# Graph stage of a graph network with experts: block additions three groups of one-hots later, one-hots made four groups ahead

## The chip, the cores and the metric

The kernel runs on one core of a Trainium2 chip. A core has TensorE (matmuls and transposes into PSUM), VectorE, ScalarE, GpSimd and SyncE, each with its own program, and 16 DMA engines. The metric is the device time of one execution in microseconds. Before the change the median of three runs is 1390.24 us (1389.19 to 1390.74).

## The reference

A graph of 6250 nodes with 256 features and 106,250 directed edges (`src`, `dst`, sorted by `dst`; both directions of 50,000 random pairs, and a loop at each node) goes through one graph layer and one layer of experts:

```python
edge_index_t = jnp.stack([src, dst], axis=1)
# graph: out = v @ w0.T + b0, plus for both directions of every edge
#        segment_sum((v @ w1.T + b1)[src], dst), in the first 128 features
x = x + gnn(layernorm(x), edge_index_t, w0_w, w0_b, w1_w, w1_b)
# experts: H = gelu(x @ W1 + b1); the best of 8 by softmax(H @ Wg + bg)
#          gives prob * (H @ Wd[e] + bd[e])
x = x + ffn(layernorm(x)[None], W1, b1, Wg, bg, Wd, bd)[0]
```

The neighbour sum runs in both directions: each node receives the sum over its edges as destination and as source. The change concerns this sum alone.

## The kernel before

The program has three parts: `prepare` (layer norm, the products with w0 and w1, codes' tables), `graph` (the neighbour sum) and `ffn` (routing and experts). Only `graph` is touched.

`graph` builds the matrix of edge counts between nodes and multiplies with it. The 49 tiles of 128 nodes are cut into 17 **bands** of three tiles (384 columns, the last one tile). For a band the counts of all 6272 sources against its 384 destinations are made on the chip: destinations go in windows of 5, and a window's counts are one matmul of two one-hot matrices (edge by source lane, edge by source tile and window column). Four windows are a **quad** (one item of PSUM, 20 quads per full band, 7 in the last), two quads a **batch** of one-hots (10 per full band, 4 in the last, 164 in all). The matrix need be made once: what a band holds for later tiles is written to DRAM (`kept`), and comes back, transposed, as **blocks** of up to four tiles for a later band (band b has 3b tiles of them, that is ceil(3b/4) blocks, 108 in all), to be added to that band's own counts, so that the other direction of the edges is in.

The engines' programs in the stage:

- VectorE: `hot(band, i)` makes batch i's one-hots (L617, L619) in one of `HOTS` buffers; the buffer is free when TensorE has done the batch that used it (`item_ok` of batch b - HOTS). `code(q)` (L225 to L233, nine small instructions) computes a tile of 128 windows' codes; it stands behind the one-hots of batch 1 in ten of the bands. `add(c)` (L628) adds block c to the counts, once ScalarE has read the whole band out of PSUM and the block's fetch has landed. `sum_sources(c - 4)` (L643) follows each addition and waits for TensorE's source product of that block. `sum_band` (L649) and `add_diagonal` (L634) come once per band.
- TensorE: `quad` (L806); `turn_block(c)` (L830) transposes the counts of block c into PSUM once they are added; `to_band` (L815) multiplies them into the destination sums; `to_sources(c - 2)` (L852) multiplies ScalarE's copy of an earlier transposed block into the source sums. The blocks of band b stand between the quads of band b+1: with m blocks over n quads, block k (from 1) behind quad ceil(k n / m) - 1 (`blocks_upto`). `turn_diagonal` (L840) stands behind quad 1, the diagonal's product behind quad 8, the transposes of a code tile (L795) behind quad 3. All items share two halves of `win_ps`; item n waits until ScalarE has read item n-2.
- ScalarE: copies each item out of PSUM in the same order: quads to `counts` (L725, the last piece L729), blocks to `turned_back` (L739), diagonals (L748), codes (L711); then issues the band's store to `kept`.
- SyncE: issues the transposed fetch of block c when block c - 6 is added. GpSimd gathers edge rows for the code tiles.

The order of each engine's program is written out by hand. Before the change VectorE's program puts the additions of the blocks beside the one-hots of the same place: behind `hot(band + 1, i)` stand the additions of a share (i + 1)/n of the band's blocks, rounded up, so that the first addition of a band stands right behind its first one-hots. `sum_band` stands behind the one-hots of batch 2, `add_diagonal` behind those of batch 3.

Of the kernel before, what the change touches and what calls it, by code (L numbers as in the profile page):

```python
# [27 lines left out]
BANDS = -(-SRC_TILES // CT)  # L28
WCOL = SRC_TILES * WIN
QUAD_W = 4  # L30
BATCH_Q = 2
BATCH = QUAD_W * BATCH_Q
PAIR = 2
HOTS = 3
WIN_BAND = 80
WIN_TILES = -(-BANDS * WIN_BAND // P)
WIN_PAD = WIN_TILES * P
# [6 lines left out]
def tiles_in(band):  # L44
    return min(CT, SRC_TILES - band * CT)


def windows_in(band):
    return -(-tiles_in(band) * P // WIN)


def quads_in(band):

    return -(-windows_in(band) // QUAD_W)


def batches_in(band):

    return -(-windows_in(band) // BATCH)
# [3 lines left out]
BATCHES_TO = [sum(batches_in(b) for b in range(n)) for n in range(BANDS + 1)]  # L63
BLOCKS = [(b, t, min(BLOCK, b * CT - t)) for b in range(BANDS) for t in range(0, b * CT, BLOCK)]
BLOCKS_TO = [sum(x[0] < n for x in BLOCKS) for n in range(BANDS + 1)]
assert windows_in(0) <= WIN_BAND
LAG_BACK = 2
LAG_ADD = 4
CODE_AFTER = 3
DIAG_AFTER = 1  # L70
DIAG_USED = 8


def at_tile(band):

    return ((band + 1) * WIN_BAND - 1) // P


def codes_in(band):

    return [] if band + 1 == BANDS else list(range(at_tile(band) + 1, at_tile(band + 1) + 1))


def blocks_upto(band, i):

    n = quads_in(band + 1)
    return BLOCKS_TO[band] + (BLOCKS_TO[band + 1] - BLOCKS_TO[band]) * (i + 1) // n


def number_items():  # L90


    numbers = {}

    def item(*what):
        numbers[what] = len(numbers)

    item("codes", 0)
    for band in range(-1, BANDS):
        c, to = (BLOCKS_TO[band], BLOCKS_TO[band + 1]) if band >= 0 else (0, 0)  # L100
        n = quads_in(band + 1) if band + 1 < BANDS else 0
        if n == 0:
            item("diagonal", band)
        for i in range(n):
            item("quad", band + 1, i)
            if i == CODE_AFTER:
                for q in codes_in(band + 1):
                    item("codes", q)
            if i == DIAG_AFTER and band >= 0:
                item("diagonal", band)  # L110
            while band >= 0 and c < blocks_upto(band, i):
                item("block", c)
                c += 1
        while c < to:
            item("block", c)
            c += 1
    return numbers


ITEMS = number_items()  # L120


def quad_item(band, i):
    return ITEMS["quad", band, i]


def code_item(q):
    return ITEMS["codes", q]


def counted_items(band):

    return ITEMS["quad", band, quads_in(band) - 1] + 1


def batch_item(b):

    band = next(n for n in range(BANDS) if BATCHES_TO[n + 1] > b)
    return quad_item(band, min((b - BATCHES_TO[band]) * BATCH_Q + BATCH_Q, quads_in(band)) - 1)
# [375 lines left out]
def graph(nc, allocators, edge_rows, edges, kept, v1p, unscale, sumT, ident_f, ident_h,  # L515
# [6 lines left out]
    with ExitStack() as ctx:  # L522
        sb, pb, sem = allocators(ctx)
        counts = sb("counts", [P, 2, SRC_TILES, BN], f16)
        src_hot = sb("src_hot", [P, HOTS, BATCH // PAIR, P, PAIR], f16)
        col_hot = sb("col_hot", [P, HOTS, BATCH // PAIR, WCOL, PAIR], f16)
        turned = sb("turned", [P, FETCHED, BLOCK, BN], f16)
# [33 lines left out]
        with nc.Fori(0, n_pass) as taken:  # L561
            with nc.Block() as block:
# [27 lines left out]
                def _(dve):  # L590
# [6 lines left out]
                    def code(q):  # L597
                        per_pass = 32 * len(range(q % RING, WIN_TILES, RING))
                        dve.wait_ge(edge_in[q % RING], dve.snap(taken * per_pass + (q // RING + 1) * 32))
                        if q:  # L600
                            dve.wait_ge(item_ok, code_item(q - 1) + 1)
                        code_tile(nc, q, step, edges, i32, ALU).then_inc(code_ok, 1)

                    def hot(band, i):

                        b = BATCHES_TO[band] + i
                        s, at = b % HOTS, band * WIN_BAND + i * BATCH
                        if b >= HOTS:
                            dve.wait_ge(item_ok, batch_item(b - HOTS) + 1)
                        if i == 0:  # L610
                            dve.wait_ge(item_read, code_item(at_tile(band)) + 1)

                        def each(row, n):
                            return codes[:, row, at:at + BATCH].rearrange("p (g w) -> p g w", w=PAIR).unsqueeze(2).to_broadcast(
                                [P, BATCH // PAIR, n, PAIR])

                        nc.vector.tensor_tensor(src_hot[:, s, :, :, :], lanes1[:, :, :].unsqueeze(1).to_broadcast([P, BATCH // PAIR, P, PAIR]),  # L617
                                                each(0, P), ALU.is_equal)
                        nc.vector.tensor_tensor(col_hot[:, s, :, :, :], cols[:, :, :].unsqueeze(1).to_broadcast([P, BATCH // PAIR, WCOL, PAIR]),  # L619
                                                each(1, WCOL), ALU.is_equal).then_inc(hot_ok, 1)  # L620

                    def add(c):
                        band, t, n = BLOCKS[c]
                        wide = tiles_in(band) * P
                        dve.wait_ge(item_read, counted_items(band))
                        dve.wait_ge(turned_in[c % FETCHED], (c // FETCHED + 1) * 16)
                        v = counts[:, band % 2, t:t + n, 0:wide]
                        nc.vector.tensor_tensor(v, v, turned[:, c % FETCHED, 0:n, 0:wide], ALU.add).then_inc(added, 1)  # L628

                    def add_diagonal(band):  # L630
                        nt = tiles_in(band)
                        dve.wait_ge(item_read, ITEMS["diagonal", band] + 1)
                        v = counts[:, band % 2, band * CT:band * CT + nt, 0:nt * P]
                        nc.vector.tensor_tensor(v, v, diag[:, band % 2, 0:nt, 0:nt * P], ALU.add).then_inc(diag_added, 1)  # L634
# [10 lines left out]
                    def sum_band(band):  # L645
                        wide = tiles_in(band) * P
                        dve.wait_ge(dst_ok, band + 1)
                        v = sumT[:, band * BN:band * BN + wide]
                        nc.vector.scalar_tensor_tensor(v, dst_ps[:, band % 2, 0:wide], unscale[:, 0:1], v, ALU.mult, ALU.add).then_inc(dst_added, 1)  # L649
# [3 lines left out]
                            sum_sources(c - LAG_ADD)  # L653

                    code(0)
                    for i in range(batches_in(0)):
                        hot(0, i)
                        if i == 1:
                            for q in codes_in(0):
                                code(q)  # L660
                    for band in range(BANDS):
                        c, to = BLOCKS_TO[band], BLOCKS_TO[band + 1]
                        n = batches_in(band + 1) if band + 1 < BANDS else 0
                        for i in range(n):
                            hot(band + 1, i)
                            if i == 1:
                                for q in codes_in(band + 1):
                                    code(q)
                            if i == 2 and band:
                                sum_band(band - 1)  # L670
                            if i == 3:
                                add_diagonal(band)
                            upto = BLOCKS_TO[band] + -(-(to - BLOCKS_TO[band]) * (i + 1) // n)
                            while c < upto:
                                add(c)
                                behind(c)
                                c += 1
                        if n == 0:
                            sum_band(band - 1)
                            add_diagonal(band)  # L680
                        while c < to:
                            add(c)
                            behind(c)
                            c += 1
# [22 lines left out]
                def _(act):  # L707
# [25 lines left out]
                    def read_block(c):  # L733
                        band, t, n = BLOCKS[c]
                        nt, at = tiles_in(band), ITEMS["block", c]
                        act.wait_ge(item_ok, at + 1)
# [6 lines left out]
                    def read_diagonal(band):  # L743
                        nt, at = tiles_in(band), ITEMS["diagonal", band]
                        act.wait_ge(item_ok, at + 1)
# [37 lines left out]
                def _(pe):  # L783
# [14 lines left out]
                    def quad(band, i):  # L798
# [5 lines left out]
                        for w in range(min(QUAD_W, windows_in(band) - i * QUAD_W)):  # L804
                            pair, half = (i % BATCH_Q * QUAD_W + w) // PAIR, w % PAIR
                            last = nc.tensor.matmul(win_ps[:, n % 2, w, 0:WCOL], src_hot[:, b % HOTS, pair, :, half],  # L806
                                                    col_hot[:, b % HOTS, pair, :, half], start=True, stop=True)
# [711 lines left out]
```

## Time and profile before

| | |
|---|---|
| median of 3 runs | 1390.24 us |
| profiled execution, its own time | 1388.18 us |
| its span | 1386.4 us |
| busy: TensorE / VectorE / ScalarE / GpSimd | 1158.4 / 811.5 / 636.4 / 191.0 us |
| one-hots (L617 + L619), 164 times | 111.9 + 192.0 us |
| block additions (L628), 108 times | 91.4 us |

The span is what the trace shows from the first to the last instruction; the execution's time lies 1.8 us above it. Busy times overlap between engines. In the waits' view "PE win_ps L806 <- ACT counts L725" means that TensorE stood idle before a matmul of line 806 until ScalarE had finished an instruction of line 725. PE is TensorE's matmuls, PEld its weight loads, ACT ScalarE, DVE VectorE.

### The profile page before, as it was taken

The numbers are of one execution on the slowest core, as the hardware profiler recorded it, in microseconds if no ns is written. First come the engines' busy times: TensorE is split into PE (matmuls) and PEld (weight loads), VectorE is DVE, ScalarE is ACT, GpSimd is POOL, SyncE is SP. The second block draws the span as 40 slices with busy tenths as digits, with TensorE's granted clock in tenths as the row PEclk, the third lists the DMA queues.
The fourth block names the chain that finished last, engine by engine and source line by source line (L and its number), as shares of the span: only waits on it lengthen the run. The fifth ranks groups of instructions, "written<-read, shape, count | busy, mean of one in ns | idle before, by whom it ended". The sixth has DMA issues, their size and how long they took to land. (4 is left out here: it accounts for less than half of the span.)

```text
span 1386.4 us, 19322 instructions
## 1 busy us (share of the span) xinstructions
PE 1158.4 (84%) x7143; PEld 773.9 (56%) x7143; DVE 811.5 (59%) x1473; ACT 636.4 (46%) x754; POOL 191.0 (14%) x185
## 2 busy tenths in 40 slices
PE   3895667778888888888899399999999279999996
PEld 1562334445555555555566245555555268888885
DVE  6884988878877766776766434334332843333332
ACT  0231888777776666766655044444543001111110
POOL 2356010000000000000000000000000044444421
PEclk8897899999999999999999699999999689999998
DMA  6123477645664443543342436555332156555520
GB/s 227 47 91 104 153 240 212 159 129 138 149 132 109 109 109 69 109 97 85 83 87 46 156 122 212 185 210 197 118 132 116 46 219 217 182 183 166 183 88 13
DMA packets 255114, 188.09 MB, mean 136 GB/s; under 512 B 154147, under 2 KB 238372, under 8 KB 254896
## 3 DMA queue, kind: packets, MB, share of 16 engines
q1 hardware_dynamic: 191600, 100.36, 26.6%
q0 software_dynamic: 11984, 46.72, 9.8%
q10 hardware_dynamic: 51440, 39.79, 8.7%
q8 instruction: 60, 0.98, 0.3%
q14 instruction: 30, 0.25, 0.1%
HBM read 65.61 MB, written 85.20 MB: 109 GB/s over the span
## 5 line engine op out<-in xcount | busy, mean ns | idle before, releaser
L725 ACT CAST counts<-win_ps 128x980 f16<-128x980 f32 (+1 forms) x311 | 285.8, 978 | 151.0 <-PE win_ps L806 150.8
L806 PE MATMUL win_ps<-col_hot,src_hot 128*128 128x245 f16 x1258 | 185.5, 280 | 58.2 <-ACT counts L725 45.1
L1479 PE MATMUL down<-wd,HT 128*128 x896 | 203.2, 380 | 0.0
L1318 PE MATMUL r_up<-r_xT,w 128*128 128x512 f32 x416 | 196.9, 598 | 0.3 <-ACT r_work L1269 0.3
L619 DVE TENSOR_TENSOR col_hot<-cols,codes 128x1960 f16<-128x1960 f16 x164 | 192.0, 1171 | 0.0
L806 PEld LDWEIGHTS win_ps<-col_hot,src_hot 128*128 128x128 f16 x1258 | 115.7, 100 | 128.7 <-issue 32.7
L1479 PEld LDWEIGHTS down<-wd,HT 128*128 128x128 f32 x896 | 166.6, 191 | 20.5
L815 PE MATMUL dst_ps<-counts,v1p 128*128 128x384 f16 (+1 forms) x914 | 159.8, 316 | 0.6 <-DVE counts L634 0.6
L739 ACT COPY turned_back<-win_ps 128x1536 f16<-128x1536 f16 (+3 forms) x108 | 137.6, 1274 | 33.5 <-PE win_ps L830 26.5
L1456 ACT COPY HT<-e_tps 128x512 f32<-128x512 f32 x56 | 32.8, 587 | 254.5 <-PE e_tps L1467 254.5
L852 PE MATMUL src_ps<-turned_back,v1p 128*128 128x512 f16 (+3 forms) x600 | 140.6, 369 | 0.5 <-DVE sumT L643 0.5
L1269 ACT ACTIVATE r_work<-r_up,b1c 128x512 f32<-128x512 f32 x104 | 71.4, 687 | 140.6 <-PE r_up L1318 140.6
L643 DVE SCALAR_TENSOR_TENSOR sumT<-src_ps,unscale,sumT 128x512 f32<-128x512 f32 (+2 forms) x108 | 77.5, 718 | 87.8 <-PE src_ps L852 87.4
L1138 DVE COPY r_work<-back 128x512 f32<-128x512 f32 x52 | 35.9, 691 | 149.2 <-PE back L1329 149.2
L617 DVE TENSOR_TENSOR src_hot<-lanes,codes 128x1024 f16<-128x1024 f16 x164 | 111.9, 682 | 12.6 <-PE win_ps L806 11.0
L628 DVE TENSOR_TENSOR counts<-counts,turned 128x1536 f16<-128x1536 f16 (+3 forms) x108 | 91.4, 847 | 46.1 <-ACT counts L729 46.1
L1441 DVE TENSOR_TENSOR e_Y<-down,bdr 128x256 f32<-128x256 f32 x56 | 23.8, 424 | 156.4 <-PE down L1479 156.4
L830 PE MATMUL win_ps<-ident_h,counts 128*128 128x128 f16 x1128 | 80.5, 219 | 40.3 <-ACT counts L725 38.0
L815 PEld LDWEIGHTS dst_ps<-counts,v1p 128*128 128x128 f16 x914 | 82.1, 98 | 40.2 <-DVE counts L634 0.9
L1408 POOL DMA_INDIRECT R<-rows,who_read x56 | 54.3, 970 | 360.7 <-SPq L1390 343.9
L1318 PEld LDWEIGHTS r_up<-r_xT,w 128*128 128x128 f32 x416 | 72.2, 192 | 56.5 <-issue 53.7
L830 PEld LDWEIGHTS win_ps<-ident_h,counts 128*128 128x128 f16 x1128 | 67.0, 97 | 62.2 <-issue 54.3
(192 smaller groups left out, 1185.9 us busy)
## 6 DMA issues: line engine op xcount, KB each, us to landing
rows<-r_work SPq DMA_DIRECT2D x26, 1024.0 KB, 4.0
wd<-in_Wd SPq DMA_DIRECT2D x8, 1024.0 KB, 7.3
X<-in_x SPq DMA_DIRECT2D x13, 512.0 KB, 8.0
residual<-X SPq DMA_DIRECT2D x13, 512.0 KB, 2.8
r_work<-residual SPq DMA_DIRECT2D x13, 512.0 KB, 5.1
rows<-r_work SPq DMA_DIRECT2D x13, 512.0 KB, 3.4
kept<-counts ACTq DMA_DIRECT2D x1, 4416.0 KB, 13.7
kept<-counts ACTq DMA_DIRECT2D x1, 4128.0 KB, 13.7
```

Of the source, the lines that this page charges most:

```text
L617: nc.vector.tensor_tensor(src_hot[:, s, :, :, :], lanes1[:, :, :].unsqueeze(1).to_broadcast([P, BATCH // PAIR, P, PAIR]), each(0, P), ALU. ...
L619: nc.vector.tensor_tensor(col_hot[:, s, :, :, :], cols[:, :, :].unsqueeze(1).to_broadcast([P, BATCH // PAIR, WCOL, PAIR]), each(1, WCOL), ...
L628: nc.vector.tensor_tensor(v, v, turned[:, c % FETCHED, 0:n, 0:wide], ALU.add).then_inc(added, 1)
L643: nc.vector.scalar_tensor_tensor(v, src_ps[:, c % 2, 0:n * P], unscale[:, 0:1], v, ALU.mult, ALU.add).then_inc(src_added, 1)
L725: last = nc.scalar.copy(counts[:, band % 2, :, at:at + full * WIN].rearrange("p h (w r) -> p h w r", r=WIN), win_ps[:, n % 2, 0:full, 0:WC ...
L739: nc.scalar.copy(back[:, c % RING, 0:nt, 0:n, :], halves(at)[:, 0:CT * BLOCK * P].rearrange("p (k t l) -> p k t l", k=CT, t=BLOCK)[:, 0:nt ...
L806: last = nc.tensor.matmul(win_ps[:, n % 2, w, 0:WCOL], src_hot[:, b % HOTS, pair, :, half], col_hot[:, b % HOTS, pair, :, half], start=Tru ...
L815: last = nc.tensor.matmul(dst_ps[:, band % 2, 0:wide], v1p[:, part, t, :], counts[:, band % 2, t, 0:wide], start=(start and t == first_til ...
L830: last = nc.tensor.transpose(to[:, k, u, :], counts[:, band % 2, t + u, k * P:(k + 1) * P], ident_h[:, :])
L852: last = nc.tensor.matmul(src_ps[:, c % 2, 0:n * P], v1p[:, part, band * CT + k, :], back[:, c % RING, k, 0:n, :], start=(k == 0 and part ...
L1318: last = nc.tensor.matmul(up[:, j % 2, :], w1[:, k, j * P:(j + 1) * P], xT[:, k, :], start=(k == 0), stop=(k == K1 - 1))
L1479: last = nc.tensor.matmul(down[:, n % 3, 0:D], HT[:, n % 3, j, :], wd[:, j, ds(e * D, D)], start=(j == 0), stop=(j == KH - 1))
```

## The change

Two constants change: `HOTS` from 3 to 4 (a fourth buffer for one-hots) and a new `LEAD` of 3. A table `ADDED_BY` says how many blocks have been added when VectorE has passed batch b: a block goes into batch x if TensorE uses it behind a quad of batch x, and its addition stands behind the one-hots of batch x + 3. `sum_band` moves from batch 2 to batch 4 and `add_diagonal` from batch 3 to batch 4 (behind the additions). What is left is added in the last two bands without one-hots between, and the sum of band 15 goes behind the fourth addition of band 16, instead of ahead of the diagonal. No other engine's program changes.

```diff
-HOTS = 3
+HOTS = 4
+LEAD = 3
...
+def added_by():
+
+
+    due = [BATCHES_TO[band + 1] + i // BATCH_Q for band in range(BANDS - 1) for i in range(quads_in(band + 1))
+           for _ in range(blocks_upto(band, i) - (blocks_upto(band, i - 1) if i else BLOCKS_TO[band]))]
+    return [sum(x + LEAD <= b for x in due) for b in range(BATCHES_TO[BANDS])]
+
+
 ITEMS = number_items()
+ADDED_BY = added_by()
...
                     code(0)
-                    for i in range(batches_in(0)):
-                        hot(0, i)
-                        if i == 1:
-                            for q in codes_in(0):
-                                code(q)
-                    for band in range(BANDS):
-                        c, to = BLOCKS_TO[band], BLOCKS_TO[band + 1]
-                        n = batches_in(band + 1) if band + 1 < BANDS else 0
+                    c = 0
+                    for band in range(-1, BANDS - 1):
+                        n = batches_in(band + 1)
                         for i in range(n):
                             hot(band + 1, i)
                             if i == 1:
                                 for q in codes_in(band + 1):
                                     code(q)
-                            if i == 2 and band:
+                            if band >= 1 and i == min(LEAD + 1, n - 1):
                                 sum_band(band - 1)
-                            if i == 3:
-                                add_diagonal(band)
-                            upto = BLOCKS_TO[band] + -(-(to - BLOCKS_TO[band]) * (i + 1) // n)
-                            while c < upto:
+                            while c < ADDED_BY[BATCHES_TO[band + 1] + i]:
                                 add(c)
                                 behind(c)
                                 c += 1
-                        if n == 0:
-                            sum_band(band - 1)
+                            if band >= 0 and i == min(DIAG_USED // BATCH_Q, n - 1):
+                                add_diagonal(band)
+                    for band in range(BANDS - 2, BANDS):
+                        if band == BANDS - 1:
                             add_diagonal(band)
-                        while c < to:
+                        while c < BLOCKS_TO[band + 1]:
+                            if c == BLOCKS_TO[BANDS - 1] + LAG_ADD:
+                                sum_band(BANDS - 2)
                             add(c)
                             behind(c)
                             c += 1
```

## Rows read from the trace of the kernel before

**Rows 1.** Busy time by stretch: PE, PEld, DVE, ACT, POOL, then clock, DMA share, GB/s

```profile
150.00:200.00 50.00, 32.80 (x228) 18.73 (x227) 45.26 (x61) 44.41 (x53) 2.10 (x2) 0.97 0.67 208
...
300.00:400.00 100.00, 79.97 (x623) 49.98 (x621) 78.28 (x111) 73.17 (x77) 4.48 (x4) 1.00 0.58 137
...
600.00:700.00 100.00, 86.34 (x693) 55.74 (x692) 69.34 (x92) 65.35 (x62) 0.00 (x0) 1.00 0.40 88
```

**Rows 2.** Waits, whole run: who waited for whom, us in total, times, longest

```profile
DVE sumT L643 <- PE src_ps L852: 87.4, 55, 3.1
...
DVE counts L628 <- ACT counts L729: 46.1, 15, 5.4
PE win_ps L806 <- ACT counts L725: 45.1, 115, 0.9
PE win_ps L830 <- ACT counts L725: 38.0, 68, 1.0
...
PE win_ps L806 <- DVE col_hot L619: 9.5, 10, 2.3
```

**Rows 3.** Timeline, band 0: start, us, engine, line; a quad, the next one-hots

```profile
150.60 0.62 PE L806 MATMUL win_ps<-col_hot,src_hot 128*128 128x245 f16 x4 [0.18 <-ACT counts L725]
151.26 0.69 DVE L617 TENSOR_TENSOR src_hot<-lanes,codes 128x1024 f16<-128x1024 f16 x1
```

**Rows 4.** Timeline, VectorE, band 11: one-hots and an addition behind them

```profile
486.06 0.68 DVE L617 TENSOR_TENSOR src_hot<-lanes,codes 128x1024 f16<-128x1024 f16 x1
...
487.74 0.95 DVE L628 TENSOR_TENSOR counts<-counts,turned 128x1536 f16<-128x1536 f16 x1
```

**Rows 5.** Timeline, start of band 2: TensorE and VectorE

```profile
176.23 0.76 DVE L628 TENSOR_TENSOR counts<-counts,turned 128x1152 f16<-128x1152 f16 x1 [2.18 <-ACT counts L729]
...
178.60 0.28 DVE L225 TENSOR_SCALAR merge<-rows,first 128x128 int32<-128x128 int32 x1
178.76 0.60 PE L806 MATMUL win_ps<-col_hot,src_hot 128*128 128x245 f16 x4 [0.21 <-DVE col_hot L619]
...
181.43 0.69 DVE L617 TENSOR_TENSOR src_hot<-lanes,codes 128x1024 f16<-128x1024 f16 x1
...
182.03 1.17 DVE L619 TENSOR_TENSOR col_hot<-cols,codes 128x1960 f16<-128x1960 f16 x1
...
183.26 1.55 PE L806 MATMUL win_ps<-col_hot,src_hot 128*128 128x245 f16 x8 [1.25 <-DVE col_hot L619]
...
187.84 0.62 PE L806 MATMUL win_ps<-col_hot,src_hot 128*128 128x245 f16 x4 [0.60 <-DVE col_hot L619]
```

**Rows 6.** Timeline, TensorE in band 1: first quads of batches 1, 2 and 4

```profile
159.51 0.60 PE L806 MATMUL win_ps<-col_hot,src_hot 128*128 128x245 f16 x4 [0.21 <-ACT counts L725]
...
161.47 0.60 PE L806 MATMUL win_ps<-col_hot,src_hot 128*128 128x245 f16 x4 [0.34 <-ACT counts L725]
...
165.00 0.61 PE L806 MATMUL win_ps<-col_hot,src_hot 128*128 128x245 f16 x4 [0.35 <-ACT counts L725]
```

**Rows 7.** Timeline, TensorE in band 5: first quads of batches 1 and 2

```profile
257.92 0.60 PE L806 MATMUL win_ps<-col_hot,src_hot 128*128 128x245 f16 x4 [0.21 <-ACT counts L725]
...
260.77 1.05 PE L806 MATMUL win_ps<-col_hot,src_hot 128*128 128x245 f16 x8 [0.47 <-ACT counts L725]
```

**Rows 8.** Timeline, TensorE in band 11: quads ahead of three blocks

```profile
490.31 1.05 PE L806 MATMUL win_ps<-col_hot,src_hot 128*128 128x245 f16 x8
...
492.95 0.83 PE L830 MATMUL win_ps<-ident_h,counts 128*128 128x128 f16 x12 [0.27 <-ACT counts L725]
...
496.22 1.05 PE L806 MATMUL win_ps<-col_hot,src_hot 128*128 128x245 f16 x8
...
497.99 0.83 PE L830 MATMUL win_ps<-ident_h,counts 128*128 128x128 f16 x12 [0.72 <-ACT counts L725]
...
501.25 1.05 PE L806 MATMUL win_ps<-col_hot,src_hot 128*128 128x245 f16 x8
...
503.90 0.83 PE L830 MATMUL win_ps<-ident_h,counts 128*128 128x128 f16 x12 [0.35 <-ACT counts L725]
```

## The prediction

> **What bounds the kernel now.** I began with the table of stretches [rows 1]. The change touches only the graph stage, from about 130 to 770 us. From 150 to 200 VectorE (45.26 of 50 us) and ScalarE (44.41) are both nearly full; from 300 to 400 VectorE is down to 78.28 of 100, and from 600 to 700 TensorE leads with 86.34 and VectorE has 69.34. So VectorE can set the pace early only, and lead time given to it can pay early only. Then the waits of the whole run [rows 2]: TensorE waits for ScalarE's emptying of the PSUM buffers (45.1 us at the one-hot products, 38.0 at the block transposes) and only 9.5 us for one-hots; VectorE waits 87.4 us for TensorE's source products and 46.1 us for the last counts of a band. The stage after 300 is thus a ping-pong of TensorE and ScalarE in which VectorE is comfortably ahead. In the timeline I asked two things: where one-hots are late, and how much time TensorE takes from the event that will now release VectorE to the moment at which it wants a block added.
>
> **What the change buys.** Call a group of one-hots a batch; TensorE uses it in two quads. At the start of band 2 VectorE sits 2.18 us before an addition because the band's last counts are not read yet [rows 5], then computes a code tile (178.60 to 181.43, 2.83 us), and the next one-hots come late. TensorE's batches start at 178.76, 183.26 and, two on, 187.84. Undisturbed in band 1 these distances are 161.47 - 159.51 = 1.96 and 165.00 - 161.47 = 3.53 [rows 6]. The excess is 2.54 + 1.05 = 3.6 us. A code tile that came in time, in band 5, still costs 260.77 - 257.92 - 1.96 = 0.9 us [rows 7] (its own transposes and copy). So 2.7 us can go. Band 3 repeats the pattern with 1.4 us. Three later additions (no more wait for the last counts) and a fourth buffer remove both: -4.1. Band 0 gains nothing, as it has no block additions, and ScalarE and VectorE each need about 1.77 us a batch there. At the stage's end the sum of band 15 no longer stands ahead of the last diagonal's addition; TensorE waited there for about 0.6 us: -0.6. Gain in all 4.7 us. The 46.1 us of VectorE's waits for counts go too, but from 300 on nobody waits behind them: worth nothing. What I bound from below and above here: at least 0, at most the 9.5 us that TensorE waits for one-hots in the run.
>
> **What it costs.** This is the heart. After the change the addition of a block due in batch x stands behind the one-hots of batch x+3, and these wait until TensorE has done the last quad of batch (x+3)-4 = x-1 (call this moment T). VectorE is faster than TensorE in most of the stage, so it will stand at that gate, as it does now in band 0: quad ends at 150.60 + 0.62 = 151.22, one-hots start at 151.26 [rows 3]. So the lead of an addition is no longer three batches; it is what TensorE needs from T to the block. VectorE needs from T: 0.04 to wake, 2.63 for two one-hot instructions and a full addition (486.06 to 487.74 + 0.95 = 488.69 [rows 4]), and 0.06 until TensorE starts (182.03 + 1.17 = 183.20, then 183.26 [rows 5]): 2.73 us. What TensorE needs from T to the transposes depends on where the block falls. With m blocks in a band, block k stands behind quad ceil(20k/m)-1, so every place can be listed by hand:
> - *Even quad, no block behind the quad before*: between T and the block lies one quad. In band 11 [rows 8] quads 10 and 11 end at 490.31 + 1.05 = 491.36 and the block starts at 492.95: 1.59. With one more quad already run ahead (496.22 + 1.05/2 = 496.8 to 497.99) it is 1.16. There are 23 such blocks: 13 between 1.16 and 1.26 (mean 1.19), nine at 1.59 or 1.60, one at 2.13. Missing: 13 x 1.54 + 9 x 1.14 + 0.6 = 30.9 us.
> - *Odd quad, no block between*: two quads, for instance 501.25 + 0.61 = 501.86 to 503.90, 2.04 [rows 8]. 24 blocks: 14 full ones miss 0.66 on average, four (interval 2.48) miss 0.25, and six band-end blocks with shorter additions miss 1.1 together. Sum 11.4 us.
> - *The other 61*: a block, a diagonal or a code tile lies between (intervals from 2.67 to 14 us); nothing, or 0.5 in all.
> - *Code tiles*: they stand between the one-hots of batch 1 and the additions behind it, and push those by 2.83 us. Two blocks (due in batch 8 of the band before, behind quads 16 and 17 of bands 9 and 10) get the whole of it: 5.6. Three band-end blocks (bands 2, 4 and 6, whose batch 8 has no block) are held by the code tile one batch earlier, 1.76 us of which has passed: about 2.8 each, 8.4.
>
> Is any of this hidden? The intervals already contain TensorE's wait for ScalarE (0.27 to 0.72 us ahead of the transposes), so only what exceeds it is counted. Behind the block TensorE has transposes, a destination product and a source product in which ScalarE catches up anyway, so ScalarE's drained buffer gives nothing back. I take it whole, as the place is on the stage's path: +56.8. Lower bound of this term: 0 (all in ScalarE's cover); upper bound: all 47 late blocks by the full 2.73 plus 14 for the codes, about 142, which no row speaks for.
>
> Moved, at no price: SyncE's transposed fetch of block c+6 waits for the addition of block c. Both move together, five blocks lie between, and VectorE shows no wait for a fetch at all. The bands' sums and diagonals move to batch 4, still four quads ahead of where TensorE needs them. The fourth buffer adds no instruction.
>
> **Sum.** 1388.18 (the profiled execution, span 1386.4) - 4.7 + 56.8 = 1440.3. It lies 2.1 under the median of the runs shown (1390.24), so in terms of the median about 1442; I say 1441.
>
> **Rivals.**
> - *Half hidden.* TensorE's 83 us of waits for ScalarE [rows 2] shrink when TensorE is late. Then the odd-quad blocks cost nothing and the even ones half: 56.8 - 11.4 - 15.5 = 30, total 1390 - 5 + 30 = 1415. Against it: those waits are already inside the intervals. Chance 0.14.
> - *The other side: faster.* The mechanism is that VectorE doesn't stand at the gate but is always a little late, because it is the stage's bottleneck; then its order moves no work, the additions come when TensorE is late too, and removing its 46 us of blind waits counts. Place: up to about 300 us, where VectorE is up to 91% busy. Price: the 4.7 above, up to 9.5: 1381 to 1386. It decides if the even-quad blocks after 300 show no wait of TensorE for an addition. Against it: 69 to 78% busy later. Chance 0.12.
> - *No measurable change* (within 0.2%, 2.8 us, what a measurement here can tell): gain and new waits cancel, both small. It needs at most a tenth of the computed waits. Chance 0.06.
> - *The clock falls as well.* The granted clock is 1.00 in both later stretches and 0.97 from 150 to 200, where TensorE is 66% busy [rows 1]; the added waits bring 86% down to about 80%, and in the bands with a wait at each block to some 68%. If 3 points of clock were lost from 300 to 770, that is 28 us at 1.2 instead of 2.4 GHz, of which matmuls (80%) cost half again: +11, total 1453. Chance 0.06; this one is inside the range.
>
> The Trainium skill (TensorE: Matmul & The Clock Gate, section "HAM oscillation — how this bites in real kernels") says that idle gaps between groups of matmuls can put the array back to the slow clock each time. The table of stretches agrees only in the early stretch, where the clock is 0.97; by the rule taken strictly the time would be the 1453 of that rival, by the rows it stays at the forecast.
>
> **Chances.** Forecast 0.62 (own range 1428 to 1455: each needed time may be off by 0.1 us at 47 blocks, the code terms may be half, a repeated wait may be met by ScalarE). Faster 0.12, same 0.07, slower 0.81. The range for 8 in 10 takes in the half-hidden and the clock rival: 1405 to 1462.
>
> **What would show it.** Waits of TensorE at the block transposes for VectorE's addition, 0.4 us now, of about 50 us; some 47 of them, 1.1 to 1.6 us at even quads, none in the band whose ten blocks all stand behind odd quads (TensorE's quads of band 14, about 605 to 655 us now). The waits for one-hots between 170 and 215 gone. VectorE's waits for the last counts gone, and waits at the one-hots for TensorE in their place. ScalarE idle longer by about the same 50 us. I am wrong if the transposes don't wait, or if the waits are there and the span is not longer by them; the size is wrong if the even-quad wait is not 1.1 to 1.6.

## The result

The changed kernel takes 1473.84 us (median of 4 runs, 1469.36 to 1479.39) against 1390.49 for the kernel before: ratio 1.060, 95% interval 1.0558 to 1.0642. The direction and the waits were forecast, the clock's part was not; the time lies 33 us over the forecast and 12 us over the upper end of the range.

The profiled execution took 1469.66 us (span 1467.9), 81.5 us more than the one of before. First the page of the changed kernel, its busy times and the lines that answer to the graph stage. TensorE's L806, L815, L830 and L852 are now L812, L821, L836 and L858; VectorE's one-hots are L627 and L629, its additions L638; ScalarE's copies of counts are L731 and L735.

```profile
PE 1182.3 (81%) x7143; PEld 783.2 (53%) x7143; DVE 813.4 (55%) x1473; ACT 636.3 (43%) x754; POOL 192.4 (13%) x185
...
L821 PE MATMUL dst_ps<-counts,v1p 128*128 128x384 f16 (+1 forms) x914 | 173.2, 334 | 0.6 <-DVE counts L644 0.6
L836 PE MATMUL win_ps<-ident_h,counts 128*128 128x128 f16 x1128 | 87.1, 229 | 100.2 <-DVE counts L638 79.9
L858 PE MATMUL src_ps<-turned_back,v1p 128*128 128x512 f16 (+3 forms) x600 | 145.2, 378 | 0.6 <-DVE sumT L653 0.5
```

The counts of instructions are those of before, and VectorE and ScalarE did the same work in the same time (813.4 against 811.5, 636.3 against 636.4). TensorE did the same 7143 matmuls in 23.9 us more (1158.4 before). That is the first hint that waits are not all of it. Next come the waits of the whole run: who waited for whom, us in total, times, longest.

```profile
DVE src_hot L627 <- PE win_ps L812: 204.4, 85, 6.0
...
ACT turned_back L745 <- PE win_ps L836: 97.5, 79, 4.9
PE win_ps L836 <- DVE counts L638: 79.9, 52, 4.5
...
PE win_ps L812 <- ACT counts L731: 48.0, 124, 0.9
...
PE win_ps L836 <- ACT counts L731: 19.4, 28, 1.0
DVE sumT L653 <- PE src_ps L858: 17.6, 13, 2.2
```

Compare with [rows 2]. VectorE's wait for the last counts is gone and its wait for source products is down from 87.4 to 17.6 us; it stands at the gate of the one-hots instead, 85 times, 204.4 us. (The gate is the wait of the one-hots for a free buffer.) TensorE waits 52 times for an addition, 79.9 us. Part of that only replaces a wait for ScalarE (L836: 38.0 before, 19.4 now), so some 61 us are new. Next come the stretches (PE, PEld, DVE, ACT, POOL, clock, DMA share, GB/s), against [rows 1]:

```profile
200.00:300.00 100.00, 71.53 (x489) 42.74 (x489) 72.12 (x94) 68.95 (x77) 4.19 (x4) 0.88 0.57 165
300.00:400.00 100.00, 73.90 (x514) 44.80 (x515) 67.02 (x97) 61.40 (x65) 5.02 (x4) 0.91 0.45 120
400.00:500.00 100.00, 73.01 (x555) 45.35 (x554) 64.41 (x86) 61.15 (x63) 0.00 (x0) 0.97 0.42 95
500.00:600.00 100.00, 73.73 (x522) 45.55 (x520) 55.36 (x75) 52.85 (x52) 0.00 (x0) 0.91 0.34 82
```

The granted clock, 1.00 from 300 us on before, is 0.91, 0.97 and 0.91. The three stretches from 300 to 600 had 0.09 + 0.03 + 0.09 of a clock less, and a stretch at 1.2 GHz shows as 0.5, so 42 us of them were at the lower level. Over the whole stage after its first 20 us, the trace's clock records give 72 us at 1.2 GHz (mean granted clock 0.95 from 156 to 850 us), against 10 before (0.99 from 155 to 768).

Here are one late block at full speed and one that met the slow clock, both in the changed kernel: first TensorE and VectorE at band 15, then TensorE and VectorE at band 11.

```profile
761.65 1.05 PE L812 MATMUL win_ps<-col_hot,src_hot 128*128 128x245 f16 x8
765.00 0.84 PE L836 MATMUL win_ps<-ident_h,counts 128*128 128x128 f16 x12 [2.30 <-DVE counts L638]
...
762.90 1.17 DVE L629 TENSOR_TENSOR col_hot<-cols,codes 128x1960 f16<-128x1960 f16 x1
763.99 0.95 DVE L638 TENSOR_TENSOR counts<-counts,turned 128x1536 f16<-128x1536 f16 x1
...
546.25 0.60 PE L812 MATMUL win_ps<-col_hot,src_hot 128*128 128x245 f16 x4 [0.71 <-ACT counts L731]
548.28 1.46 PE L836 MATMUL win_ps<-ident_h,counts 128*128 128x128 f16 x12 [1.43 <-DVE counts L638]
549.54 2.38 PE L821 MATMUL dst_ps<-counts,v1p 128*128 128x384 f16 x8
551.75 1.46 PE L858 MATMUL src_ps<-turned_back,v1p 128*128 128x512 f16 x6
...
545.57 0.69 DVE L627 TENSOR_TENSOR src_hot<-lanes,codes 128x1024 f16<-128x1024 f16 x1 [2.37 <-PE win_ps L812]
546.18 1.17 DVE L629 TENSOR_TENSOR col_hot<-cols,codes 128x1960 f16<-128x1960 f16 x1
547.27 0.95 DVE L638 TENSOR_TENSOR counts<-counts,turned 128x1536 f16<-128x1536 f16 x1
```

At band 15 the addition ends at 763.99 + 0.95 = 764.94 and the transposes start at 765.00, the 0.06 of the forecast; TensorE had stood idle 2.30 us. At band 11 the same happens with 1.43 us of idle time, and then the same twelve transposes take 1.46 instead of 0.84 us and the eight products 2.38 instead of 1.46: TensorE is at half its clock, and VectorE, whose gate is the end of TensorE's quads, is released later too.

### The profile page after: what moved, and what is told of

It reads as the page before. It is cut to its first block and busy times, and to the rows that moved or that the text cites. A ratio compares the mean times of both kernels' runs of the same rounds, so it can differ in the third digit from the quotient of the medians.

```text
span 1467.9 us, 19322 instructions
## 1 busy us (share of the span) xinstructions
PE 1182.3 (81%) x7143; PEld 783.2 (53%) x7143; DVE 813.4 (55%) x1473; ACT 636.3 (43%) x754; POOL 192.4 (13%) x185
## 5 line engine op out<-in xcount | busy, mean ns | idle before, releaser
L731 ACT CAST counts<-win_ps 128x980 f16<-128x980 f32 (+1 forms) x311 | 285.4, 978 | 166.7 <-PE win_ps L812 166.6
L812 PE MATMUL win_ps<-col_hot,src_hot 128*128 128x245 f16 x1258 | 185.6, 280 | 55.5 <-ACT counts L731 48.0
L627 DVE TENSOR_TENSOR src_hot<-lanes,codes 128x1024 f16<-128x1024 f16 x164 | 113.2, 690 | 205.8 <-PE win_ps L812 204.4
L629 DVE TENSOR_TENSOR col_hot<-cols,codes 128x1960 f16<-128x1960 f16 x164 | 192.6, 1174 | 0.0
L812 PEld LDWEIGHTS win_ps<-col_hot,src_hot 128*128 128x128 f16 x1258 | 115.9, 100 | 126.4 <-issue 42.2
L821 PE MATMUL dst_ps<-counts,v1p 128*128 128x384 f16 (+1 forms) x914 | 173.2, 334 | 0.6 <-DVE counts L644 0.6
L836 PE MATMUL win_ps<-ident_h,counts 128*128 128x128 f16 x1128 | 87.1, 229 | 100.2 <-DVE counts L638 79.9
L858 PE MATMUL src_ps<-turned_back,v1p 128*128 128x512 f16 (+3 forms) x600 | 145.2, 378 | 0.6 <-DVE sumT L653 0.5
L836 PEld LDWEIGHTS win_ps<-ident_h,counts 128*128 128x128 f16 x1128 | 70.6, 102 | 125.4 <-DVE counts L638 99.0
L821 PEld LDWEIGHTS dst_ps<-counts,v1p 128*128 128x128 f16 x914 | 86.5, 103 | 47.0 <-issue 11.4
L858 PEld LDWEIGHTS src_ps<-turned_back,v1p 128*128 128x128 f16 x600 | 59.4, 101 | 60.2 <-issue 10.0
L638 DVE TENSOR_TENSOR counts<-counts,turned 128x1536 f16<-128x1536 f16 (+3 forms) x108 | 91.5, 848 | 0.0
```

The lines of the kernel that those rows point to most:

```text
L731: last = nc.scalar.copy(counts[:, band % 2, :, at:at + full * WIN].rearrange("p h (w r) -> p h w r", r=WIN), win_ps[:, n % 2, 0:full, 0:WC ...
L821: last = nc.tensor.matmul(dst_ps[:, band % 2, 0:wide], v1p[:, part, t, :], counts[:, band % 2, t, 0:wide], start=(start and t == first_til ...
L836: last = nc.tensor.transpose(to[:, k, u, :], counts[:, band % 2, t + u, k * P:(k + 1) * P], ident_h[:, :])
L858: last = nc.tensor.matmul(src_ps[:, c % 2, 0:n * P], v1p[:, part, band * CT + k, :], back[:, c % RING, k, 0:n, :], start=(k == 0 and part ...
```

## The experiments

The theory after the result had two parts: the additions wait at the gate of batch x-1 as forecast, about 60 us; and the waits let TensorE's clock fall, about 20 us. The rivals were that late additions hurt in themselves, that the code tiles' term was mis-sized, or that waits beget waits. Each kernel ran in 3 rounds beside the kernel before, whose median was between 1390.2 and 1391.2 us throughout.

**The fourth buffer alone** (kernel before):

```diff
-HOTS = 3
+HOTS = 4
```

> The kernel before with a fourth buffer for one-hots and nothing else: the additions stay where they were. Theory (the fourth buffer is harmless, what costs is that an addition stands behind one-hots that wait for the batch just before it): no waits of TensorE for additions, the late one-hots at the start of bands 2 and 3 shrink by about half, so 1386 to 1390 us. Rival (the buffer itself, one-hots made further ahead, disturbs the stage): above 1395 us.

1390.4 us, ratio 0.9994 (0.9979 to 1.0009). The buffer is harmless, and by itself it buys nothing that can be measured. Its trace is that of its longest execution (1397.30 us, 31 us at 1.2 GHz in the stage), so only its waits are read here. TensorE's waits for one-hots in bands 2 and 3 fell from 6.0 to 4.3 us, not by half, and two new ones in band 5 add 2.1; in all they are 10.1 us (9.5 before). VectorE's wait for the last counts grew to 58.9 us (46.1): with one batch more in hand it arrives earlier at the same blind wait.

**The additions ahead of the one-hots of their batch** (changed kernel):

```diff
+                            while c < ADDED_BY[BATCHES_TO[band + 1] + i]:
+                                add(c)
+                                behind(c)
+                                c += 1
                             hot(band + 1, i)
...
                                 sum_band(band - 1)
-                            while c < ADDED_BY[BATCHES_TO[band + 1] + i]:
-                                add(c)
-                                behind(c)
-                                c += 1
```

> The changed kernel with the additions of a batch (and their source sums) placed ahead of the one-hots of that batch instead of behind them; same LEAD of 3, same four buffers. An addition due in batch x is then held only by the gate of batch x-2. Theory (the gate at x-1 makes all the waits, and they bring the slow clock): intervals grow by at least the 1.77 us of a batch, 1.16 + 1.77 = 2.9 is over the 2.73 needed, so the waits at the transposes fall from 80 to under 6 us (about 1.5 each where a code tile stands ahead), TensorE's clock comes back to 0.99 or more in the stage, and the time is 1385 to 1392 us. Rival (late additions hurt in themselves, through the fetches behind them): still above 1430 us.

1392.74 us, ratio 1.0019 (1.0008 to 1.0031). The same additions, in the same order, on one side of a wait instead of the other, make 81 us. These are two of TensorE's waits in this kernel:

```profile
PE win_ps L812 <- ACT counts L731: 48.0, 122, 0.9
PE win_ps L836 <- ACT counts L731: 36.2, 66, 1.0
```

The wait for ScalarE ahead of the transposes is back at 36.2 (38.0 before), and the one for additions has fallen from 79.9 to 6.7 us, three waits at the end of bands 2, 4 and 6, behind code tiles. Band by band (from the first quad of one band to that of the next) bands 8 to 15 are within 0.03 us of the kernel before. So where no code tile is near, late additions and their fetches do no harm, and the gate made the loss. Waits and time end a little above what was expected (6 and 1392 us), and the clock of the stage is 0.98, not 0.99: 20 us at 1.2 GHz.

**LEAD 2** (changed kernel):

```diff
-LEAD = 3
+LEAD = 2
```

> The changed kernel with LEAD 2 instead of 3: an addition due in batch x stands behind the one-hots of x+2, whose gate is the end of batch x-2. Theory (the distance of buffers minus lead sets the gate, and one batch more covers the 2.73 us): the waits for additions fall from 80 to 5 to 10 us, only where a code tile stands ahead of a band-end addition; half-clock stretches 10 to 25 us; 1388 to 1395 us. Rival (it is the placement of the bands' sums and diagonals at batch 4, not the gate): little better than 1474 us.

1392.72 us, ratio 1.0001 (0.9980 to 1.0022), waits for additions 6.7 us: the same three waits as in the kernel above. The diagonals stayed at batch 4 and the bands' sums moved to batch 3; in the kernel above both stood at batch 4, at the same time, so their place is not what cost the 81 us. It did cost something in the changed kernel, see below.

**Five buffers, LEAD 3, five fetched blocks** (changed kernel; with six fetched blocks a fifth buffer did not fit into SBUF and wasn't measured):

```diff
-HOTS = 4
+HOTS = 5
...
-FETCHED = 6
+FETCHED = 5
```

> The changed kernel (LEAD 3) with five buffers for one-hots, and five instead of six for fetched blocks, which makes room for the fifth (with six it did not fit into SBUF). With LEAD 2 and four buffers the waits for additions were 6.7 us and the time that of the kernel before. Theory (buffers less lead decides, not the lead): again gate x-2, waits for additions 5 to 12 us, 1387 to 1396 us. Rival (the lead itself costs, or five fetched blocks are too few): over 30 us of waits, above 1420 us.

1395.72 us, ratio 1.0037 (1.0021 to 1.0053), waits for additions 10.1 us, five of them, up to 5.0. So it is the difference of buffers and lead that decides: 4 - 3 costs 83 us, 4 - 2 and 5 - 3 nothing to 5 us. Whether the few us between the last two come from the deeper lead or from the fifth instead of the sixth fetched block isn't shown.

**The code tile behind the additions** (changed kernel):

```diff
                             hot(band + 1, i)
-                            if i == 1:
-                                for q in codes_in(band + 1):
-                                    code(q)
...
                                 c += 1
+                            if i == 1:
+                                for q in codes_in(band + 1):
+                                    code(q)
```

> The changed kernel with the code tiles placed behind the additions of batch 1 instead of ahead of them; nothing else. Theory of the separate code term: the five long waits (excess over an ordinary one 3.4, 2.4, 2.9, 2.8 and 2.8 us in the changed kernel's trace) shrink, but for the three that belong to batch 9 the code tile only moves from one batch to the next and stays ahead of them, so about 6 us go: 1466 to 1470 us by the median of 1474. Rival (the code term was the mis-sized one, its after-effects make up the missing 30 us): 1445 us or less.

1464.86 us, ratio 1.055 (1.0532 to 1.0567): 9 us less than the changed kernel, between the two expectations. In the trace the two long waits behind quads 16 and 17 of bands 9 and 10 (from the end of the last quad of the batch before, 5.57 us each) fell to the ordinary 2.74 and 2.75, 5.6 us together, exactly the term; a third block in band 10 took back 0.8, the three of bands 2, 4 and 6 stayed nearly as they were, and the time at 1.2 GHz fell from 72 to 58 us. The code term was sized rightly where this run tests it, and is not the missing part.

**TensorE kept busy in the wait** (changed kernel; `due_at` lists each block's band and quad, the extra matmuls go to a part of PSUM that nothing reads):

```diff
+FILL, FILL_ODD = 28, 14
...
+                    def filler(c):
+                        band, where = due_at[c]
+                        if where is None or where < 4:
+                            return
+                        ahead = {where - 1} if where % BATCH_Q == 0 else {where - 1, where - 2}
+                        if ahead & {i for b, i in due_at.values() if b == band}:
+                            return
+                        if band:
+                            pe.wait_ge(dst_added, band)
+                        for _ in range(FILL if where % BATCH_Q == 0 else FILL_ODD):
+                            nc.tensor.matmul(dst_ps[:, (band + 1) % 2, 384:512], ident_h[:, :], ident_h[:, :], start=True, stop=True)
...
                         at = ITEMS["block", c]
+                        filler(c)
```

> The changed kernel with TensorE busy while it would wait: ahead of the transposes of the ordinary late blocks (from quad 4 on, where no block lies between) stand 28 (even quad) or 14 (odd quad) extra 128-column matmuls into an unused part of PSUM, about 1.6 and 0.8 us, which fits into the wait. Nothing reads them. Theory (of the 81 us lost in the profiled execution, about 60 are waits and 20 to 25 are matmuls at 1.2 instead of 2.4 GHz, which the idle time brings): the end of the waits doesn't move, the half-clock stretches between 150 and 850 us fall from about 70 to under 20 us, and the time drops by 12 to 22 us, to 1452 to 1462. Rival (the missing part is waits that follow from waits, the clock costs nothing since TensorE then waits anyway): 1474 us or more.

1454.98 us, ratio 1.0468 (1.0451 to 1.0486): 19 us faster than the changed kernel, with 1008 matmuls more. The clock records give 31 us at 1.2 GHz in the stage (72 without the filler).

**More filler** (the diff is against the kernel with filler above):

```diff
-FILL, FILL_ODD = 28, 14
+FILL, FILL_ODD = 32, 16
+LONG = {0: 66, 5: 46, 12: 60, 28: 80, 35: 66}
...
-                        for _ in range(FILL if where % BATCH_Q == 0 else FILL_ODD):
+                        for _ in range(LONG.get(c, FILL if where % BATCH_Q == 0 else FILL_ODD)):
```

> The kernel with filler matmuls in the waits, with more of them: 32 and 16 instead of 28 and 14, and 46 to 80 in the five long waits behind code tiles. Theory (the clock follows TensorE's idle time; with the filler as it was, 1455 us, half-clock stretches of 31 us were left, against 72 without and 10 in the kernel before): under 20 us of them, 1447 to 1453 us, that is about 1390 plus 61 us of waits. Rival (what is left of the slow clock comes from elsewhere): 1455 us or more.

1451.97 us, ratio 1.0425 (1.0384 to 1.0467). These are its stretches and one late block of band 11; here L853 is the filler, L865 the transposes, L837 the products and L654 the addition.

```profile
300.00:400.00 100.00, 85.85 (x823) 60.40 (x821) 71.51 (x100) 65.16 (x69) 5.03 (x4) 1.00 0.43 105
400.00:500.00 100.00, 87.17 (x880) 62.81 (x878) 65.55 (x94) 59.01 (x60) 0.00 (x0) 1.00 0.40 97
500.00:600.00 100.00, 87.90 (x822) 61.74 (x819) 59.97 (x81) 57.52 (x56) 0.00 (x0) 0.98 0.35 86
...
532.71 1.95 PE L853 MATMUL dst_ps<-ident_h 128*128 128x128 f16 x32
534.50 0.83 PE L865 MATMUL win_ps<-ident_h,counts 128*128 128x128 f16 x12
535.17 1.46 PE L837 MATMUL dst_ps<-counts,v1p 128*128 128x384 f16 x8
...
533.30 0.95 DVE L654 TENSOR_TENSOR counts<-counts,turned 128x1536 f16<-128x1536 f16 x1
```

The clock is back at 1.00 and 0.98, the transposes take 0.83 us again and the products 1.46. The addition ends at 534.25 and the transposes start at 534.50, 0.25 late: here the filler runs a little over the wait. Such overruns sum to some 6 us over 20 blocks (0.1 to 0.6 us each, one of 1.2). The filler gave back 22 us by medians (1473.8 - 1452.0) and 18 by the two profiled executions (1469.7 - 1451.9); with the overruns put back that is 24 to 28. The forecast of this run held, and 7 us are left at 1.2 GHz in the stage. What remains over the kernel before, 61 us by medians and 64 by profiled executions, is the waits: 60.8 of them (see below), less the gain of 4.3, plus 6 of overruns, make 62.

**No addition behind a band's first one-hots** (kernel before, four buffers): the gain without the cost.

```diff
-HOTS = 3
+HOTS = 4
...
-                            while c < upto:
+                            while i and c < upto:
```

> The kernel before with four buffers, and no addition behind a band's first one-hots (they follow behind the second and the code tile); everything else as before. It takes the forecast's gain alone: VectorE's 2.18 us wait for the last counts ahead of the code tile goes. Theory of the gain: batches 1 to 4 of bands 2 and 3 lose their excess, TensorE's 9.5 us of waits for one-hots fall to about 4, 1384 to 1388 us. Rival (the gain is taken back, by a slow clock or by ScalarE, which is full there): 1389 to 1392 us.

1384.98 us, ratio 0.9946 (0.9928 to 0.9963). Bands 2, 3 and 4 are 2.2, 2.1 and 1.7 us shorter, 6.0 together; band 7 is 1.7 longer.

The 1.7 us of band 4 are no late one-hots. They are a stretch at 1.2 GHz that the kernel before had there and this one has not. Here is the same place at the end of the band, in the kernel before and in the next kernel of this section:

```profile
252.68 2.76 PE L852 MATMUL src_ps<-turned_back,v1p 128*128 128x512 f16 x6
...
248.10 1.46 PE L852 MATMUL src_ps<-turned_back,v1p 128*128 128x512 f16 x6
```

Band 7 of this kernel holds such a stretch that the kernel before has not (granted clock 0.86 from 338 to 350 us). The time at 1.2 GHz in the stage is 10 us in both, so the change of order itself is worth 2.2 + 2.1 = 4.3 us, which is also what the profiled executions differ by (1388.18 - 1383.91). The forecast had 4.1 for it.

**The same with three buffers**, so that one line of the kernel before is changed:

```diff
-                            while c < upto:
+                            while i and c < upto:
```

> The kernel that beat both (no addition behind a band's first one-hots, four buffers; 0.9946 of the kernel before) with three buffers again. Theory (what paid is that VectorE no longer waits for a band's last counts; the fourth buffer adds one batch of lead against the code tile's 2.83 us): about half of the gain stays, 1386 to 1389 us. Rival (the buffer is not needed): 1383 to 1385 us. Rival (the buffer made the gain): 1390 us.

1382.21 us (1381.89 to 1383.20), ratio 0.9938 (0.9918 to 0.9958): the lowest median of all. The rival held, no buffer is needed. This is the start of band 2 in this kernel:

```profile
176.62 0.28 DVE L225 TENSOR_SCALAR merge<-rows,first 128x128 int32<-128x128 int32 x1
...
179.45 0.75 DVE L628 TENSOR_TENSOR counts<-counts,turned 128x1152 f16<-128x1152 f16 x1
...
179.63 0.60 PE L806 MATMUL win_ps<-col_hot,src_hot 128*128 128x245 f16 x4 [0.22 <-ACT counts L725]
...
182.48 1.06 PE L806 MATMUL win_ps<-col_hot,src_hot 128*128 128x245 f16 x8 [0.47 <-ACT counts L725]
```

Against [rows 5]: the code tile starts at once, the addition follows it at 179.45 without a wait, and batch 2 starts 182.48 - 179.63 = 2.85 us after batch 1, for 4.50 before. That 2.85 is the 1.96 of [rows 6] and the 0.9 of a code tile of [rows 7]. Nothing in this stage is at 1.2 GHz after its first 20 us, so bands 2 to 4 are 6.7 us shorter here, of which part is clock. This kernel and the one with four buffers differ by 2.8 us, but in separate sets, with executions that overlap (1381.89 to 1383.20 and 1382.63 to 1386.27) and intervals that overlap; that the three buffers are the faster isn't shown.

## Why the prediction was right on the waits and wrong on the time

- **The gate.** This was right. In the changed kernel the interval from the end of the last quad of batch x-1 to the transposes is 2.74 or 2.75 us for nearly every ordinary late block (2.73 forecast). The intervals of 1.16 us grew by 1.59, those of 1.59 by 1.15, those of 2.04 by 0.71. The blocks behind odd quads with a block between them don't wait: TensorE's quads of band 14, ten blocks, took 50.73 us, 50.75 before, in a run that is 81 us longer. The intervals that grew did so by 60.8 us together (forecast 56.8). One in band 3 shrank by 2.0, since its one-hots no longer come late; that belongs to the gain.
- **The code tiles.** This was right where the tile stands directly ahead: 3.98 and 3.53 us, for 2.73 + 2.83 less the intervals of 1.59 and 2.04, that is 3.97 and 3.52. The three band-end ones, forecast at about 2.8 each for the tile, grew by 3.78, 2.43 and 3.28 us.
- **Moved, at no price.** This was wrong for the bands' sums. Behind the one-hots of batch 4 the sum now stands ahead of the addition (in band 12 from 573.13 us on, 0.61 long, with the addition at 573.66). In bands 10 to 13 that addition is the one due behind quad 2, which the forecast had among the 61 at nothing, and its interval of 2.67 became 3.27 us; the first block of band 16 grew by 0.71. Together that is 3.1 us, most of the 4.0 by which the waits exceed the forecast.
- **Nothing hidden.** This was right. The half-hidden rival had the odd-quad blocks at nothing and the even ones at half; they grew by 0.71 and by the whole 1.15 to 1.59.
- **The gain.** Of the 4.7 us, the 4.1 in bands 2 and 3 were right: 4.3 if taken alone. The 0.6 at the stage's end did not come: TensorE stands idle 0.6 us before the last diagonal's product in both kernels (the L821 line above; 0.6 before too). In the changed kernel the 4.3 can't be read off the bands' lengths, which hold the new waits and the slow clock as well; its sign came, TensorE's waits for one-hots from 170 to 215 us are gone.
- **What failed: the clock.** I had the mechanism as a rival of its own, priced at +11 us "from 300 to 770" with a chance of 0.06, and put it beside the forecast instead of on top of it, so the sum had no term for it. It is no alternative to the waits, it comes with them. Read from the rows there are 61 us more at 1.2 GHz and matmuls 23.9 us longer (13.4 at the destination products, 6.6 at the transposes, 4.6 at the source products). What is left of the stage's growth, 81.4 - 60.8 + 4.3, is 25 us of time, and the filler runs give 18 to 28. 1388.2 - 4.7 + 56.8 + 25 = 1465 would have been 4 us under the profiled execution. The price was low for a reason that can be named: 3 points of clock are what the early stretch of the kernel before had lost, where no wait in TensorE's rows exceeds the 1.25 us at 183.26 [rows 5]; 52 waits of up to 4.5 us took 9, 3 and 9 points from the three stretches from 300 to 600 us.
- **The range** ended at 1462. It allowed for errors of the waits or for a small loss of clock, and not for the two together.

On the page TensorE: Matmul & The Clock Gate of the Trainium skill, section "HAM oscillation — how this bites in real kernels", the rule is that idle gaps between groups of matmuls can put the array back to the slow clock. The runs agree with it (a granted clock of 0.91 from 300 to 400 us with the gaps, 1.00 with the gaps filled). The same section of the Trainium skill takes the penalty as half of the throttled time, by which an estimate for the 61 us more would be 31 us; here about 25 were measured. In band 4 above, where TensorE is busy through the whole stretch, the half fits: six matmuls took 2.76 instead of 1.46 us.

## What to carry to other kernels

When work is moved behind an instruction that waits, its lead is no longer its distance in the program but the time from what releases that wait to its use: list the places of use and compare this interval with what stands between; buffers minus lead decided nearly all of it here. When a change adds idle gaps to TensorE (here 52 waits of 0.4 to 4.5 us), put the clock into the sum, not only among the rivals: it cost 0.4 us for each microsecond of new wait. And where a small gain and a large cost sit in one change, look for the line that holds the gain alone; here it was one condition, 0.6% below the kernel before.

## What the runs showed of the hardware

A stall of 1.43 us for VectorE was followed by transposes at 1.2 GHz at 548 us, while longer ones, 2.30 us at 765 and 771, were not. Which gaps make the clock fall stays open; what is shown is the sum over a stage. And extra matmuls in a wait made a kernel 18 to 22 us faster with 1374 matmuls more on the very engine that sets its pace. A single stretch at 1.2 GHz that comes or goes changes a band by 1.7 us (bands 4 and 7 of two kernels above), as much as the gain in one band that was looked for: before a difference of that size is put down to a change, the clock of both traces has to be compared.
